# Attention values and their weight sums in four column groups of TensorE, evicted per half

### What does this kernel compute?

```python
matrix_bd = rel_shift(jnp.matmul(q_v, p.transpose(0, 1, 3, 2)))[:, :, :, :T] * scale
scores = jnp.matmul(q_u, k.transpose(0, 1, 3, 2)) * scale + matrix_bd
attn = jax.nn.softmax(scores, axis=-1)
out = jnp.matmul(attn, v)
out = out.transpose(0, 2, 1, 3).reshape(B, T, Hh * d)
return out @ Wo + bo          # h = h + this
```

### What was edited?

The weights stay unnormalised: ScalarE sums nothing, VectorE inverts nothing per step, and GpSimd multiplies nothing. In its place TensorE multiplies a matrix of ones by the same turned weights, which leaves each query's sum of weights, repeated over 32 rows, in the second half of o_p's columns. Each sequence's values go to the column group of 32 that its number gives (b % 4), and its sums to the group two further on, so that four groups are used in one step. o_p is filled by a whole half (four steps) and evicted once: a reciprocal of 128x256 sums, then two multiplications of 64x256. The evicted rows lie by sequence, not by head, so four DMAs per half (16 rows of 1 KB each) place them by head into xn_t, from which the projection reads. All projections of a query half wait for the placements of all its heads, so the projections of the last query half come after the last placement; the first two come at steps 63 and 65 of the loop.

```diff
-    WIDE = 4 * s.TT
+    WIDE = 2 * s.TT
+    GROUP = 2 * s.DK
+    O_PLACES = 8
-    MOMENTS_BESIDE = (N - 3, N - 1)
-    PROJECT_BESIDE = (N - 5, N - 3, N + 3)
+    MOMENTS_BESIDE = (N + 1, N + 3)
+    PROJECT_BESIDE = (N - 1, N + 1)
...
+            def place_values(m):
+                head, a = half_of(m)
+                sp.wait_ge(o_copied, 2 * (m + 1))
+                for i in range(4):
+                    sp.dma_start(o_rows[s.DK * head:s.DK * (head + 1), a, i, :],
+                                 o_t[GROUP * i:GROUP * i + s.DK, WIDE * (m % O_PLACES):WIDE * (m % O_PLACES + 1)])\
+                      .then_inc(o_placed[m], 16)
...
+                    if half >= 6:
+                        place_values(half - 6)
             load_bd(HALVES - 1, 0)
             load_bd(HALVES - 1, 1)
+            for m in range(HALVES - 6, HALVES):
+                place_values(m)
...
-            for n in range(N):
-                pool.wait_ge(inverted, n + 1)
-                data = e_sb[:, n % E_SLOTS, :, 0:s.T]
-                nc.gpsimd.tensor_tensor(data, data, inverse[:, n % E_SLOTS, :]..., ALU.mult).then_inc(normed, 1)
...
-                pe.wait_ge(normed, n + 1)
+                pe.wait_ge(exp_done, 2 * (n + 1))
...
-                wait(pe, o_copied, n // 2)
+                wait(pe, o_copied, 2 * (n // HALF_STEPS))
...
-                for i, b in enumerate(batches):
-                    place = s.TT * (2 * (n % 2) + i)
-                    for j in range(2):
+                for j in range(2):
+                    for i, b in enumerate(batches):
+                        row, place = GROUP * (b % 4), s.TT * (b // 4)
                         c = s.TP * j + s.TT * i
-                        last = nc.tensor.matmul(o_p[rows, place:place + s.TT], v_sb[:, b, j, head // 2, cols],
-                                                e_t[:, n % 2, c:c + s.TT], start=(j == 0), stop=(j == 1))
+                        nc.tensor.matmul(o_p[row:row + GROUP, place:place + s.TT],
+                                         v_sb[:, b, j, s.DK * head:s.DK * head + GROUP], e_t[:, n % 2, c:c + s.TT],
+                                         start=(j == 0), stop=(j == 1))
+                    for i, b in enumerate(batches):
+                        row, place = GROUP * ((b + 2) % 4), WIDE + s.TT * (b // 4)
+                        c = s.TP * j + s.TT * i
+                        last = nc.tensor.matmul(o_p[row:row + GROUP, place:place + s.TT], ones[:, :],
                                                 e_t[:, n % 2, c:c + s.TT], start=(j == 0), stop=(j == 1))
...
             def project(f):
-                pe.wait_ge(o_copied, LAST_ADDED[f])
+                for m in range(HALVES):
+                    if half_of(m)[1] == a:
+                        pe.wait_ge(o_placed[m], 16 * 4)
...
             def copy_values(m):
+                dve.wait_ge(o_ready, HALF_STEPS * (m + 1))
+                if m >= O_PLACES:
+                    dve.wait_ge(o_placed[m - O_PLACES], 16 * 4)
+                nc.vector.reciprocal(inverse[:, :], o_p[:, WIDE:2 * WIDE]).then_inc(inverted, 1)
+                dve.wait_ge(inverted, m + 1)
+                for i in range(2):
+                    rows, beside = slice(2 * GROUP * i, 2 * GROUP * (i + 1)), slice(2 * GROUP * (1 - i), 2 * GROUP * (2 - i))
+                    nc.vector.tensor_tensor(o_t[rows, WIDE * (m % O_PLACES):WIDE * (m % O_PLACES + 1)], o_p[rows, 0:WIDE],
+                                            inverse[beside, :], ALU.mult).then_inc(o_copied, 1)
...
-                if 6 <= n and n % 2 == 0:
-                    copy_values((n - 6) // 2)
+                if n >= 2 * HALF_STEPS and n % HALF_STEPS == 0:
+                    copy_values(n // HALF_STEPS - 2)
```

More of the change, by code:

```diff
@@ L57, in __init__ @@
         self.SCALE = float(self.DK) ** -0.5
-        self.VW = 3 * self.DK
+        self.VW = self.D + self.DK
         self.PW = 512
@@ L103, in build @@
             parts = sbm("parts", [PARTS, 2, 2, s.PADDED], F32R)
-            v_sb = sbm("v_sb", [PARTS, s.B, 2, s.H // 2, s.VW])
+            v_sb = sbm("v_sb", [PARTS, s.B, 2, s.VW])
             h_sb = sbm("h_sb", [s.TT, s.BLOCKS, s.D])
@@ L719, in _ @@
             nc.gpsimd.memset(h_t[:, :, :, s.T:s.TP], 0.0).then_inc(pads_cleared, 1)
-            nc.gpsimd.memset(v_sb[:, :, :, :, :], 0.0).then_inc(v_set, 1)
+            nc.gpsimd.memset(v_sb[:, :, :, :], 0.0).then_inc(v_set, 1)
             pool.wait_ge(v_set, 1)
@@ L875, in attend_block @@
     RESIDUAL_BESIDE = (N - 10, N - 8, N - 6)
-    LAST_ADDED = (N // 2 - 5, N // 2 - 4, N // 2 - 1, N // 2)
-    MOMENTS_BESIDE = (N - 3, N - 1)
-    PROJECT_BESIDE = (N - 5, N - 3, N + 3)
+    MOMENTS_BESIDE = (N + 1, N + 3)
+    PROJECT_BESIDE = (N - 1, N + 1)
     KEYS_OF = (PARTS, s.T - PARTS)
@@ L887, in attend_block @@
         e_sb = sb("e_sb", [s.TT, E_SLOTS, 2, EW])
-        e_sum = sb("e_sum", [s.TT, E_SLOTS, 2])
-        inverse = sb("inverse", [s.TT, E_SLOTS, 2])
+        ones = sb("ones_v", [PARTS, GROUP])
+        inverse = sb("inverse", [PARTS, WIDE])
         e_t = sb("e_t", [PARTS, 2, 2 * s.TP])
@@ L918, in attend_block @@
         inverted = sem("inverted")
-        normed = sem("normed")
+        ones_set = sem("ones_set")
         e_turned = sem("e_turned")
@@ L924, in attend_block @@
         o_copied = sem("o_copied")
+        o_placed = [sem(f"o_placed{m}") for m in range(HALVES)]
         attention_ready = sem("attention_ready")
@@ L935, in attend_block @@
         h_tiles = h_sb.rearrange("p (b a) c -> p a b c", a=2)
-        o_tiles = o_t[:, :].rearrange("p (b a t) -> p a b t", a=2, t=s.TT)
+        o_rows = xn_t[:, :, :].rearrange("p (a x) (i y) -> p a (x i) y", a=2, i=2)
         def half_of(m):
@@ L1060, in _ @@
             nc.gpsimd.memset(e_sb[:, :, :, s.T:EW], 0.0).then_inc(e_cleared, 1)
+            nc.gpsimd.memset(ones[:, :], 1.0).then_inc(ones_set, 1)
             nc.gpsimd.tensor_tensor(h_sb[:, :, :], h_sb[:, :, :],
@@ L1064, in _ @@
               .then_inc(h_biased, 1)
-            for n in range(N):
-                pool.wait_ge(inverted, n + 1)
-                data = e_sb[:, n % E_SLOTS, :, 0:s.T]
[L1069 to L1072, removed]
+            for pair in range(1, s.H // 2):
+                for i in range(s.PAIRS):
                     turn_queries(pair, i)
@@ L1137, in values @@
                 wait_weights(pe, n)
-                wait(pe, o_copied, n // 2)
+                wait(pe, o_copied, 2 * (n // HALF_STEPS))
                 if n == 0:
                     pe.wait_ge(v_copied, 4 * s.PAIRS)
-                rows = slice(2 * s.DK * (head // 2), 2 * s.DK * (head // 2 + 1))
-                cols = slice(s.DK * (head % 2), s.DK * (head % 2 + 2))
-                for i, b in enumerate(batches):
-                    place = s.TT * (2 * (n % 2) + i)
-                    for j in range(2):
-                        c = s.TP * j + s.TT * i
-                        last = nc.tensor.matmul(o_p[rows, place:place + s.TT], v_sb[:, b, j, head // 2, cols],
+                    pe.wait_ge(ones_set, 1)
+                for j in range(2):
+                    for i, b in enumerate(batches):
+                        row, place = GROUP * (b % 4), s.TT * (b // 4)
+                        c = s.TP * j + s.TT * i
+                        nc.tensor.matmul(o_p[row:row + GROUP, place:place + s.TT],
[5 more added lines that the diff above has]
+                        last = nc.tensor.matmul(o_p[row:row + GROUP, place:place + s.TT], ones[:, :],
                                                 e_t[:, n % 2, c:c + s.TT], start=(j == 0), stop=(j == 1))
@@ L1162, in project @@
             def project(f):
-                pe.wait_ge(o_copied, LAST_ADDED[f])
                 a, batches = quarter(f)
+                for m in range(HALVES):
+                    if half_of(m)[1] == a:
+                        pe.wait_ge(o_placed[m], 16 * 4)
+                place = s.TT * (f % 2)
                 for i in range(4):
-                    last = nc.tensor.matmul(a_p[f][0:s.TT, s.D * i:s.D * (i + 1)], o_tiles[:, a, batches.start + i, :],
+                    last = nc.tensor.matmul(a_p[f][0:s.TT, s.D * i:s.D * (i + 1)], o_rows[:, a, i, place:place + s.TT],
                                             wo_sb[:, :], start=False, stop=True, skip_group_check=True)
@@ L1189, in _ @@
                     project(PROJECT_BESIDE.index(n))
+            project(LAST - 1)
             project(LAST)
@@ L1206, in exps @@
                     nc.scalar.activation(e_sb[:, n % E_SLOTS, a, 0:s.T], x_neg[:, n % 2, a, :], ACT.Exp, scale=-1.0,
-                                         bias=neg_max[:, n % 2, a:a + 1], accum_out=e_sum[:, n % E_SLOTS, a:a + 1])\
+                                         bias=neg_max[:, n % 2, a:a + 1])\
                       .then_inc(exp_done, 1)
@@ L1244, in copy_raw @@
                   .then_inc(raw_by_dve, 1)
-            def invert(n):
-                dve.wait_ge(exp_done, 2 * (n + 1))
```

(9 more changed lines are left out.)

### What did one profiled run look like?

One profiled execution on the slowest core, in us unless ns is written; L12 is line 12 of the kernel. 1 busy time (PEld: TensorE's weight loads), 2 busy tenths in 40 slices (PEclk: granted clock), 3 DMA queues, 4 the chain that ended last, 5 costly groups with the idle time before them and its releaser, 6 DMA issues.

```text
span 345.5 us, 5611 instructions; the slowest of 8 cores (337.3 to 345.5 us)
## 1 busy us (share of the span) xinstructions
PE 303.5 (88%) x1763; PEld 232.0 (67%) x1763; DVE 214.4 (62%) x581; ACT 161.6 (47%) x463; POOL 148.5 (43%) x108
## 2 busy tenths in 40 slices
PE   1699999999999998487988999989879899999960
PEld 1588787788888886343865677656657667767750
DVE  0496998485363003578352687777768788876543
ACT  3305460403030002667264687767768677544633
POOL 1367405485960000430912764448445945434300
PEclk9999999999999999569555599999999999999995
DMA  7974023513011000003998999998999999871004
GB/s 156 238 190 151 0 67 125 190 46 146 2 53 39 4 0 3 1 0 91 250 255 220 250 284 290 267 296 258 296 297 288 290 294 271 253 224 57 1 2 120
DMA packets 44619, 54.10 MB, mean 157 GB/s; under 512 B 4247, under 2 KB 42486, under 8 KB 43182
## 3 DMA queue, kind: packets, MB, share of 16 engines
q1 hardware_dynamic: 44590, 53.74, 54.2%
HBM read 27.76 MB, written 18.86 MB: 135 GB/s over the span
## 4 chain that ended last, share of the span: by engine, by line
DMA 28%; PE 17%; ACT 5%; DVE 5%; SPq 2%; issue 2%; ACTq 0%; DVEq 0%
DMA scratch_scores<-raw_sb 21%; DMA bd<-scratch_scores 6%; PE o_p L1147 6%; PE e_p L1129 3%; PE o_p L1116 2%; PE s_p L1102 2%; SPq L1002 1%; ACT parts L795 1%; ACT e_sb L1206 1%; PE raw_p L1166 1%; PE raw_p L1159 1%; ACT h_sb L1232 1%; DMA q_stack<-parts 1%; DVE x_neg L1259 1%; PE h_p L738 1%
## 5 line engine op out<-in xcount | busy, mean ns | idle before, releaser
L1069 POOL TENSOR_TENSOR e_sb<-e_sb,inverse 128x504 f32<-128x504 f32 x64 | 65.8, 1028 | 73.5 <-DVE inverse L1248 72.1
L375 PE MATMUL gram_p<-x_parts 128*128 128x512 f32 x336 | 83.2, 356 | 0.0
L1206 ACT ACTIVATE e_sb<-x_neg,neg_max 128x252 f32<-128x252 f32 x128 | 63.5, 498 | 38.6 <-DVE neg_max L1259 35.3
L1147 PE MATMUL o_p<-e_t,v_sb 128*32 128x128 f32 x512 | 69.7, 281 | 8.6 <-DVE y L1273 4.6
L375 PEld LDWEIGHTS gram_p<-x_parts 128*128 128x128 f32 x336 | 62.9, 188 | 10.9 <-issue 0.9
L1147 PEld LDWEIGHTS o_p<-e_t,v_sb 128*32 128x32 f32 x512 | 52.1, 112 | 20.8 <-issue 15.5
L1259 DVE CUSTOM_DVE_ANT_0 x_neg<-s_p,bd 128x252 f32<-128x252 f32 x128 | 48.2, 414 | 24.5 <-DMA bd<-scratch_scores 17.6
L316 POOL TENSOR_TENSOR x_raw<-x_raw,m_rows 128x3200 f32<-128x3200 f32 (+2 forms) x6 | 43.4, 7232 | 44.8 <-DMA x_raw<-in_x_rest 34.1
L1129 PE MATMUL e_p<-ident,e_sb 128*128 128x128 f32 x256 | 44.2, 298 | 0.0
L378 PE MATMUL gram_p<-x_parts 128*128 128x512 f32 x112 | 44.2, 395 | 0.0
L1199 ACT ACTIVATE raw_sb<-raw_p 128x272 f32<-128x272 f32 x112 | 37.6, 384 | 11.7 <-PE raw_p L1087 11.5
(11 more groups left out here) (173 smaller groups left out, 326.4 us busy)
## 6 DMA issues: line engine op xcount, KB each, us to landing
scratch_scores<-raw_sb SPq DMA_DIRECT2D x32, 544.0 KB, 7.8
bd<-scratch_scores SPq DMA_DIRECT2D x32, 504.0 KB, 5.9
x_raw<-in_x_rest SPq DMA_DIRECT2D x4, 1600.0 KB, 8.1
q_stack<-parts SPq DMA_DIRECT2D x24, 128.0 KB, 6.7
k_stack<-parts SPq DMA_DIRECT2D x24, 128.0 KB, 6.6
x_raw<-in_x_rest SPq DMA_DIRECT2D x1, 1536.0 KB, 10.7
x_in<-in_x_own SPq DMA_DIRECT2D x2, 512.0 KB, 8.9
x_raw<-in_x_rest SPq DMA_DIRECT2D x1, 768.0 KB, 7.7
```

Of the source, the lines that this page charges most:

```text
L375: nc.tensor.matmul(gram_p[bank][:, 0:2 * lags * s.D], high, data[:, t + lag:t + lag + lags, :, :].rearrange("p t a c -> p (t a c)"), start ...
L1069: nc.gpsimd.tensor_tensor(data, data, inverse[:, n % E_SLOTS, :].unsqueeze(2).to_broadcast([s.TT, 2, s.T]), ALU.mult).then_inc(normed, 1)
L1147: last = nc.tensor.matmul(o_p[rows, place:place + s.TT], v_sb[:, b, j, head // 2, cols], e_t[:, n % 2, c:c + s.TT], start=(j == 0), stop=( ...
L1206: nc.scalar.activation(e_sb[:, n % E_SLOTS, a, 0:s.T], x_neg[:, n % 2, a, :], ACT.Exp, scale=-1.0, bias=neg_max[:, n % 2, a:a + 1], accum_ ...
```

### How fast was the old version?

| | us |
|---|---|
| time, median of 3 runs (lowest to highest) | 345.47 (344.57 to 347.5) |
| the profiled execution: its time / span of its slowest core | 347.44 / 345.5 |
| TensorE busy over the span | 303.5 (88%) |
| VectorE, ScalarE, GpSimd busy | 214.4 (62%), 161.6 (47%), 148.5 (43%) |
| 250 to 270 us: TensorE, VectorE, ScalarE busy of 20 us; DMA share | 18.24, 16.12, 14.38; 0.98 |
| 310 to 330 us: the same | 20.00, 10.91, 10.09; 0.13 |
| VectorE's eviction of o_p, 32x512 (even head / odd head) | 0.686 / 0.681 |
| from the end of the last values (333.0) to the end of the last moments (336.7) | 3.6 |
| last four loads of bd issued at | 283.17, 291.44, 299.63, 307.78 |

### What happened to the run time?

The edit cost 6.2% of the run time.

The kernel with the change takes 367.22 us (median of 4 runs, 365.81 to 367.96), against 345.83 us before: a ratio of 1.062, with an interval of 1.057 to 1.066. It is 21 us slower, where 4.5 had been forecast.

A forecast was written before the change was run, and what follows sets the result against it. The prediction took the score loop through DRAM to pace the kernel from 207 to 312 us, then TensorE to set the end. About -2 us for the last steps and +7 for the end summed to +5: 350 us, range 342 to 360.

The forecast's parts named there:

- -2 us for the steps: Last steps: 3.5 us from shorter values and about 1 from GpSimd's multiply, against +3 of stalls; net about -2 us.
- +7 for the end: After the last values: eviction, issues, landing, two projections and moments take 10.5 us where 3.6 lay before; +7 us.
- pace unchanged: Score loop: VectorE's work goes from 7.1 to about 7.8 us per half of 9.0, which just fits, so no cost.
- the loop through DRAM: Between 207 and 312 us scores passing through DRAM pace the kernel, 9.0 us per half; TensorE savings there gain nothing.
- the last two (+3): Steps 60 and 64: TensorE stalls nearly 2 us at each eviction with nothing to hide it; +3 us.
- the shorter steps: TensorE's steps: values fall from 0.99 to about 0.55 us a step, worth 3.5 us over the last eight steps only.
- Column groups do run side by side: Values on TensorE: column groups overlap as row groups do, about 0.55 us a step; one after another given 6 in 100.
- The forecast's rival: Score loop: earlier raw copies tighten a half from 9.0 to 8.2 us, kernel ends at 341; faster overall given 0.18.

### Why was the prediction wrong?

The forecast was 350 us (342 to 360) against 345.5 before; the kernel took 367.2. The direction was right, but by the end alone: the sum had -2 us for the steps and +7 for the end, and the steps took 12 us more and the end 8. The size was off by a factor of nearly five.

**The main cause: evicting once per half leaves TensorE idle, and the granted clock falls to half.** At each of the 16 evictions VectorE needs 2.65 us (a reciprocal of 1.76 and two multiplications of 0.44), and TensorE, with one bank for all values, typically idles 1.85 us of it, 29.5 us at 15 of them together. Between 212 and 330 us the mean granted clock is 0.84, where it was 1.00 before. With TensorE given 1.3 us of useless multiplications in that wait, and nothing taken off any path, the clock was 0.96 and the kernel took 360.4 us: 6.8 us back for doing more. The Trainium skill, "TensorE: Matmul & The Clock Gate", section "HAM oscillation — how this bites in real kernels", describes a kernel whose recurring waits, there for DMA, throttle TensorE again in each round. This trace agrees in part, with 38 of 118 us at half clock: after the waits that ended at 241.85 and 261.44 us the clock stayed at 1.00 up to the next wait.

**The second cause: SyncE's queue.** The four small placements per half took 3.5 us of issue time in a queue whose stores and loads of the scores pace the kernel. With the wait filled, moving all 64 placements to GpSimd brought the time from 360.4 to 354.7 us with the whole computation; leaving 40 of them out gave nearly the same, 353.8. With the clock still low, leaving them out gave 366.5, so nearly nothing: the two limits stood side by side, and the second showed only when the first was gone. The prediction counted these DMAs at the end alone and gave their issues in the steps no time at all.

**The step that failed: "pace unchanged".** The forecast held VectorE's 7.8 us of work against a half of 9.0, concluded that it fits, and took TensorE's stall of "nearly 2 us" to be hidden by the loop through DRAM at all evictions but the last two (+3). Over the ten halves from VectorE's step 16 to its step 56 (median of the eight cores) a half took 8.79 us before and 9.75 after. The stall as such was not what lengthened it: with the wait filled and 40 placements left out the evictions were as long and held the values up as long, and a half took 8.84. Filling the wait alone gave 9.48, leaving out the placements alone 9.67. So two terms that the forecast put at nothing made the pace, and removing either alone gave little of it back: the clock that the idle stretches leave, at which the shorter steps should have been priced, and the issues in SyncE's queue. The work did fit as busy time: VectorE was busy 94 of the 118 us; but a busy share says nothing of who waits meanwhile.

**The end: right in kind, a little small.** Eviction 2.7 (measured 2.65), issues and landing of the placements, two projections and the moments were to take 10.5 us in place of 3.6. They took 11.7; the excess is mainly the projections, which ran at half clock after a wait of 6.6 us (about 2 us each instead of 1.1). With nothing placed, the wait filled and the projections at full clock, the end took 6.6 us on the slowest core and the kernel 350.2.

**What held.** Column groups do run side by side: sixteen instructions in 0.57 us, forecast at 0.55. The reciprocal's 1.755 us was forecast at 1.9 from those of 2 and 16 elements. The gain of about 2 us that the forecast had for the steps is not shown: with the wait filled and 40 placements left out the last values ended at 331.2 us against 333.0 before on the slowest core, but by the median of the eight cores at 328.3 against 328.8, and with the wait filled and all placements issued by GpSimd at 332.9 on the slowest core. The forecast's rival, that the loop through DRAM would tighten to 8.2 us, did not come about in any run.

So the 21 us divide, by the medians as one suspect after another was removed, into 6.8 (the clock), 6.7 (issues in the queue), 3.6 (the last placements) and 4.3 that were left; of these the trace shows 3.0 in the last eviction and the projections and moments behind it, and the other 1.3 stay open. Another order of removal would divide the first two otherwise.

### What carries over to other kernels?

Where an engine's work is to fit "in the idle time", ask who waits for the result while it runs: a long eviction of a single bank is a stall of TensorE, however low VectorE's share. Price the steps at the clock that the new gaps leave, and read the granted clock by windows before anything else; useless work in a gap is a cheap experiment that tells the clock from the wait. Small DMAs cost issue time in the queue that carries them, so put them on an engine that paces nothing, and if removing a suspect gains nothing, try it again once the other suspect is gone.

### What was not expected of the hardware?

With idle stretches of 1.85 us, and TensorE busy 96 of 118 us overall, the clock came down again and again. Yet the kernel before had a window with less work at full clock:

```profile
252.00:256.00 4.00, 2.24 (x19) 1.68 (x19) 1.79 (x7) 1.86 (x8) 1.24 (x2) 1.00 1.04 350
```

There TensorE was busy 2.24 of 4 us at a granted clock of 1.00; after the change, in the same stretch, it was busy without a break at half clock:

```profile
252.00:256.00 4.00, 4.00 (x40) 2.64 (x42) 2.13 (x10) 2.71 (x9) 0.00 (x0) 0.50 1.03 304
```

The four narrow column groups do not pull the clock down by themselves: with the wait filled and 40 placements left out it was 1.00 in the windows from 212 to 330 us, with the same groups. Whether they make it more ready to fall than the work before did was not separated from the gaps. The run without the reciprocal, whose evictions are half as long, still had a clock of 0.86, but there the late loads made gaps of their own.
